# Moving the scatter DMAs of batches 0 to 3 around the two masking operations in GpSimd's queue

### Which function is being tuned?

```python
def reference(x, w_qkv, w_out, Wg, W1, W3, W2, c, wmod):      # x: (8, 256, 128) f32
    sa, ca, ga, sb, cb, gb = split6(silu(c) @ wmod)           # ga, gb kept away from 0
    h = layernorm(x) * (1 + ca) + sa
    q, k, v = heads(h @ w_qkv)                                # 16 heads, width 8
    # each window of 64 queries sees its own and the previous 64 keys, causal
    attn = softmax(where(mask, q @ kcat.T / 8 ** 0.5, -inf))
    x = x + ga * ((attn @ vcat) @ w_out)
    h = layernorm(x) * (1 + cb) + sb
    top_vals, top_idx = top_k(h @ Wg.T, 2)
    expert = (silu(h @ W1[e].T) * (h @ W3[e].T)) @ W2[e].T    # HID = 352, for each e
    x = x + gb * sum(softmax(top_vals) * expert[top_idx])
```

### What was edited?

Passes b = 3 to 6 of GpSimd's loop are reordered. Both pairs of batch b - 3 are now issued in pass b: the first pair in front of masked k, behind a wait for the projections of q and k of batch b + 1, the second pair behind masked q, after a wait for the output transposes of batch b - 1. Masked q has a new wait for the maxima of the second half of batch b. The pair of batch b - 2 at the end of the pass stays only in the last two passes.

```diff
             for b in range(B):
+                if 3 <= b < B - 1:
+                    pool.wait_ge(qk_done, b + 2)
+                    rows_chosen(b - 3)
+                    scatter_tile(b - 3, 0)
                 if b + 1 < B:
                     mask_k(b + 1)
-                if b >= 3:
+                if b == B - 1:
                     pool.wait_ge(pv_done, 2 * b)
                     scatter_tile(b - 3, 1)
                 if b + 1 < B:
+                    if b >= 3:
+                        pool.wait_ge(nd_ready, 2 * b + 2)
                     mask_q(b + 1)
+                if 3 <= b < B - 1:
+                    pool.wait_ge(ont_done, b)
+                    scatter_tile(b - 3, 1)
                 if b == 0:
                     inv_std(2, 4, 4)
                     inv_std(3, 8, 4)
...
                     inv_std(4, 12, 4)
                 if b >= 1:
                     inv_std2(b - 1)
-                if b >= 2:
+                if b >= B - 2:
                     rows_chosen(b - 2)
                     scatter_tile(b - 2, 0)
                 gate_wout(b)
```

### What did one profiled run look like?

How to read it: one execution, slowest core, us unless ns; L and a number is a source line. 1 busy time by engine, 2 the same in 40 slices (tenths; PEclk the granted TensorE clock), 3 DMA queues, 4 the chain that set the end, 5 groups by cost and what they waited for, 6 DMA issues and landing times.

```text
span 258.8 us, 7670 instructions
## 1 busy us (share of the span) xinstructions
PE 210.3 (81%) x2697; PEld 144.5 (56%) x2699; DVE 174.5 (67%) x548; ACT 115.4 (45%) x259; POOL 126.3 (49%) x125
## 2 busy tenths in 40 slices
PE   7876698999989899898875799999999999991000
PEld 2443365665657556474453567777887788771000
DVE  4695799898697896969673687875543444441691
ACT  4334444556555465545444443334444434433520
POOL 6638262525918467282805247476444344434250
PEclk9999999999999999999999999999999999998555
DMA  6429920000000000010102112235221211101941
GB/s 179 130 56 429 440 110 3 4 3 22 21 3 24 23 24 23 3 33 10 36 13 61 33 35 71 61 94 133 73 53 53 64 51 46 44 23 29 316 122 41
DMA packets 16491, 19.35 MB, mean 75 GB/s; under 512 B 2578, under 2 KB 14998, under 8 KB 16202
## 3 DMA queue, kind: packets, MB, share of 16 engines
q1 hardware_dynamic: 13786, 14.43, 17.5%
q0 software_dynamic: 2240, 4.28, 5.2%
q10 hardware_dynamic: 432, 0.20, 0.3%
HBM read 13.03 MB, written 6.13 MB: 74 GB/s over the span
## 4 chain that ended last, share of the span: by engine, by line
PE 63%; DVE 18%; ACT 7%; DMA 4%; issue 3%; POOL 2%; SPq 1%; DVEq 0%; POOLq 0%; ACTq 0%
PE pair L763 10%; PE pair L735 8%; PE pair L738 8%; DVE nd L1025 5%; PE pair L546 4%; PE pair L743 4%; PE pair L567 4%; ACT pt L855 4%; PE pair L511 4%; PE pair L552 3%; PE pair L483 2%; DVE fin_b L1364 2%; PE pair L582 2%; PE pair L756 2%; PE pair L541 2%
## 5 line engine op out<-in xcount | busy, mean ns | idle before, releaser
L1477 POOL DMA_INDIRECT ranked<-y_sb,ix_u x36 | 35.5, 987 | 38.7 <-ACT y_sb L944 26.8
L855 ACT ACTIVATE pt<-pair 128x1024 f32<-128x1024 f32 x32 | 33.0, 1030 | 28.7 <-PE pair L552 28.7
L1340 DVE TENSOR_TENSOR gated<-pair,act 128x352 f32<-128x352 f32 x36 | 18.8, 523 | 39.3 <-PE pair L738 28.4
L1025 DVE TENSOR_REDUCE nd<-pair 128x8 f32<-128x1024 f32 x32 | 37.7, 1220 | 5.3 <-PE pair L511 4.9
L1425 POOL DMA_INDIRECT routed<-pay,row_u x32 | 32.1, 1002 | 9.6 <-issue 7.7
L763 PE MATMUL pair<-we_sb,gated_t 128*128 x216 | 30.6, 278 | 0.8 <-ACT y_sb L944 0.8
L735 PE MATMUL pair<-we_sb,x_t 128*128 x72 | 28.8, 481 | 0.4 <-ACT x_t L938 0.4
L1391 POOL TENSOR_TENSOR rstd<-veps,cf_sb 128x2 f32<-128x2 f32 x8 | 6.0, 748 | 45.7 <-DVE veps L1065 45.7
L763 PEld LDWEIGHTS pair<-we_sb,gated_t 128*128 128x128 f32 x216 | 26.9, 191 | 1.8 <-issue 1.4
L738 PE MATMUL pair<-we_sb,x_t 128*128 x72 | 27.4, 463 | 0.0
L928 ACT ACTIVATE act<-pair 128x352 f32<-128x352 f32 x36 | 16.7, 465 | 15.2 <-PE pair L735 15.1
(11 more groups left out here) (169 smaller groups left out, 392.6 us busy)
## 6 DMA issues: line engine op xcount, KB each, us to landing
we_sb<-we SPq DMA_DIRECT2D x1, 4352.0 KB, 18.3
xt_in<-routed SPq DMA_DIRECT2D x36, 64.5 KB, 1.8
mod_bc<-mod_rows SPq DMA_DIRECT2D x1, 2048.0 KB, 7.2
fin_y<-ranked SPq DMA_DIRECT2D x8, 256.0 KB, 4.8
out<-fin_b SPq DMA_DIRECT2D x8, 128.0 KB, 1.8
x_all<-x SPq DMA_DIRECT2D x1, 768.0 KB, 6.1
ranked<-y_sb,ix_u POOLq DMA_INDIRECT x36, 2.3
routed<-pay,row_u POOLq DMA_INDIRECT x32
```

What stands on the lines that cost most here:

```text
L855: act.activation(pt[:, 2 * half:2 * half + 2, :].rearrange("p j k -> p (j k)"), src[:, :], ACT.Exp).then_inc(done, 1)
L1025: dve.tensor_reduce(nd[:, :, 2 * half:2 * half + 2, 0].rearrange("p s j -> p j s"), src[:, :].rearrange("p (j s k) -> p j s k", j=2, s=4), ...
L1477: pool.indirect_dma_start(ranked[:, :], bass.IndirectOffsetOnAxis(ap=ix_u[q][:, 0:1], axis=0), y_sb[q][:, :], None, bounds_check=TOPK * TO ...
```

### How long did it take before?

| what | value |
|---|---|
| time, median of 3 runs | 265.36 us (261.89 to 267.37) |
| the profiled execution's own time | 260.63 us |
| its span | 258.8 us |
| TensorE matmul busy | 210.3 us (81%) |
| VectorE busy | 174.5 us (67%) |
| GpSimd busy | 126.3 us (49%) |
| ScalarE busy | 115.4 us (45%) |
| share of the chain that ended last | PE 63%, DVE 18%, ACT 7%, DMA 4%, issue 3%, POOL 2% |

### Faster or slower?

Faster: a run takes 0.58% less time than it did.

| what | before | after |
|---|---|---|
| median, 41 runs each | 263.22 us | 260.88 us |
| lowest and highest | 260.29, 268.58 us | 258.65, 264.99 us |
| ratio after to before | | 0.9942, 95% interval 0.992 to 0.9965 |
| profiled execution: span, granted clock | 258.8 us, 0.958 | 261.3 us, 0.934 |

The ratio compares fast runs alone, which is why it is not the quotient of the two medians (0.991). It is a gain of 263.22 x 0.0058 = 1.5 us (0.9 to 2.1). The profiled execution after happened to run at a lower TensorE clock than that of before, so its span says nothing about the change; the batch loop does from pass 3 on (62 to 130 us), where the granted clock was 1.00 in both.

The account below looks back on a forecast made before the run. The prediction took TensorE to set most of the batch loop's end, with the chain passing through VectorE once in each middle batch, lengthened by GpSimd. It summed 265.4 - 1.3 = 264.1 us, range 261.3 to 266.3.

Parts of the forecast that it names:

- The hold-up of 2.22 us: VectorE's 16-number operation while masked k runs: this first block was said to cost nothing, its result needed about 1.6 us later.
- TensorE can win only what it waits for: VectorE's chain gets about 0.45 us shorter per batch; TensorE gains only its waits for the maxima, 1.3 us in three.
- The estimate of when masked q ends: GpSimd: scatters, masked k and masked q from 95.15 end at about 101.7 instead of 102.55, just ahead of the copy at 101.88.
- Batch 6: Batch without a norm: TensorE is not waiting for the maxima there, so no gain was expected.
- The way to the other side: Masked k late, or later scatter landing holding up VectorE's payload write: some 0.5 us in each of four batches, 267.4 us.

### Why was the prediction right?

The prediction was 1.3 us less (264.1 from 265.4), by a small change; measured were 1.5 us less, 0.9942 of before (0.992 to 0.9965), which on 265.4 is 263.8 us.

**The cause.** GpSimd's masked q for the next batch, the long operation that spreads q into its four masked copies, used to run until 102.55 in the time of pass 5, across the small copy of the top expert values on VectorE, which began at 101.88 and took 0.71 us. Now masked q ends at 101.71, the copy begins at 101.78 and takes 0.15. Expert choice, norm and the first maxima of the next scores follow in VectorE's queue, and TensorE waits for those maxima. The stretch of the loop that holds them, from TensorE's mask matmuls (L499) in the second half of a batch to those of the next batch, went from 7.28 to 6.85 us in passes 3 to 5. Two measurements show that it is this: with 0.87 us of work of no use put on GpSimd between masked k and masked q, everything else as in the change, the scatters start where they did, the copy takes 0.78 us, the stretch is 7.35 to 7.48 us and the time is 0.998 of before; and with only the second pair of scatters moved, which alone takes masked q out of the way, the stretch is 6.85 and the loop from pass 3 to pass 7 takes 70.15 us, as with the whole change (70.17) and 1.47 less than before (71.62). The time of that last kernel settles less: it was 1.002 of before in one comparison and 0.990 in another.

**The hold-up of 2.22 us costs nothing.** The prediction set aside the far longer block that masked k put on an operation of 16 numbers. Right: where that block stayed (2.25 us, only the second pair moved) the loop was no longer, and where it was taken away without getting masked q out of the way (only the first pair moved, 0.19 us) the kernel was 1.038 of before: masked q had been pushed further into the expert choice, and the copy took 2.5 us.

**TensorE can win only what it waits for.** The prediction capped the gain by the wait of the score matmuls for VectorE's maxima, 1.3 us in three waits, although VectorE itself gets 0.5 us per pass. Passes 3, 4 and 5 gave 0.42, 0.43 and 0.44 us, 1.29 in all, and TensorE's matmuls (L541) no longer wait for the maxima.

**The estimate of when masked q ends.** 101.7 was predicted by adding the pieces in their new order, and 101.71 was measured. The margin is 0.07 us in pass 5 and as small in pass 4 (86.36 against 86.43), and with masked q 0.8 us later the gain is gone.

**Batch 6 was mis-sized.** The prediction had nothing from the last of the four changed passes, for TensorE doesn't wait for the maxima there. In that pass itself this holds (6.83 against 6.76 us). But VectorE is earlier at its end, and pass 7 then takes 8.82 us to the output transposes instead of 9.09. With pass 6 put back to the old order this was 9.12 again, so the 0.27 us come from that pass. One half can be read, from TensorE's mask matmuls on: VectorE's payload write (the rows for the scatters) ends 0.84 us after they start instead of 1.40, and the transposes of the payload start 1.41 us after them instead of 1.54. The other half lies behind these: from the start of the matmuls that weight the values (L567) to ScalarE's copy of their output (L867) it was 1.16 us instead of 1.33, and 1.33 again with the old order in pass 6. By that copy the whole 0.27 us is there (2.94 instead of 3.21); why the second half came is open. With 1.29, less 0.07 and less 0.04 in the other periods, plus 0.27, the loop is 1.45 us shorter, near the middle of what was timed.

**A collision that was not counted.** GpSimd is free earlier, so the gated output weights now run beside VectorE's payload write, which takes 0.82 us instead of 0.61, and TensorE waits for it 3 times, 0.8 us in all. Nearly nothing of that is left at the next step: from the mask matmuls to the projection of k took 2.40 us (91.90 to 94.30) against 2.39 before. In the kernel before, the projection of q couldn't have come earlier either: ScalarE's modulated input was there at 93.82 and it started at 93.87.

**The way to the other side** was masked k late for the scores, or the payload tile, which is written again two batches later, held up by the later landing of the scatters. Masked k ended 0.87 us before its reader, and the small copy that waits for the landing started 0.32 us after the mask matmuls, against 0.34 before.

**What is held up and what isn't.** The operation on the maxima, with two SBUF sources, was held by masked k (2.22 us) and was free beside a scatter issue (0.19 us); the top_v copy, from SBUF to SBUF, was held by masked q (0.71 us); the scaling of the attention output, with one source in PSUM, took 0.42 us within masked q and the same 0.42 in pass 7, where GpSimd was idle. The Trainium skill, page "SBUF — State Buffer", section "Who interferes with whom", has a VectorE instruction with two SBUF inputs contend with GpSimd instructions that read SBUF, and copies in a two-port mode with GpSimd at large. By that rule, the trace agrees in these cases, with one thing not shown: no trace here tells whether the top_v copy ran in such a mode.

### What carries over to other kernels?

When two engines hold each other up, look for the operation that is held up on the chain, not for the one that is held up longest: here 2.22 us were free and 0.71 us were worth 0.4 us in each of three passes. Cap the gain by the wait of the engine that sets the end, then follow the freed engine one pass further, where a rest may be cashed in. And for a change of half a per cent read the stage in the trace: the loop of an unchanged kernel repeated within 0.01 us, where the timed ratio of one and the same kernel went from 1.002 to 0.990.

### What did the runs show of the hardware?

- A VectorE copy with one SBUF source began within a scatter issue on GpSimd and was held beyond it: begun at 105.77 while a scatter was issued from 105.34 to 106.30, it lasted until about 108.22, the end of masked q, which had begun only at 106.31. An operation with two SBUF sources beside such an issue took 0.19 us. So a copy that begins within a scatter's issue can still be held through the long GpSimd operation behind it: 2.49 us instead of the 0.15 without a neighbour. It was seen in each of the four changed passes (2.49 to 2.58 us), and not tried by itself. Not every overlap holds a copy: another one of 128x4 numbers (L1078, also SBUF to SBUF) took 0.16 us within GpSimd's small power (L1391) in the kernel before.
- Two operations of VectorE with a source in PSUM weren't held by masked q: the copy of the expert scores took 0.16 us in the middle of it, and the scaling of the attention output 0.42.
- One kernel's executions draw different courses of TensorE's clock. With the loop at 70.17 us in both, the span of the change was 261.3 us at a mean granted clock of 0.934 and 257.2 at 0.954; the levels that show are 2.4 GHz (1.00) and stretches with 1.2 GHz mixed in (0.73 from 140 to 150 us), after TensorE had waited for the first expert tile. The start of the program varies too: what comes before pass 3 took 60.2 to 62.2 us in eight traces.
